# Matmuls without a reader in the TensorE waits of the five stages behind the attention block

### Which function is being tuned?

```python
x = x + _L0_xattn_ref(...)          # attention block
x = x + _L0_ffn_ref(...)            # attention block
x = x + _L1_xattn_ref(...)          # attention block
x = x + _L1_ffn_ref(_layernorm(x), ...)     # layer1_experts: 8 experts and a shared one, relu squared
x = x + _L2_xattn_ref(_layernorm(x), ...)   # layer2_attention: 3 gathered rows for each token, two heads
x = x + _L2_ffn_ref(_layernorm(x), ...)     # layer2_experts: 4 experts, each with a norm of its hidden row
x = x + _L3_xattn_ref(_layernorm(x), ...)   # layer3_attention: causal
x = x + _L3_ffn_ref(_layernorm(x), ...)     # layer3_experts: top 1 of 8 and a residual MLP

def _L1_ffn_ref(x, router_w, w_fc, w_proj, shared_fc, shared_proj):
    ...
    for e in range(E):
        out = out + _mlp(flat, w_fc[e], w_proj[e]) * combine[:, e:e + 1]
    out = out + _mlp(flat, shared_fc, shared_proj)

def _L2_ffn_ref(h, router_w, rn_g, rn_b, w1, ln_g, ln_b, w2, on_g, on_b):
    ...
    hid = jnp.einsum('bsd,edh->bseh', h, w1)
    hid = jax.nn.relu(layer_norm(hid, ln_g, ln_b))
    expert_out = jnp.einsum('bseh,ehd->bsed', hid, w2)
```

### What does the change do?

A new helper issues n matmuls of the identity with the 256 columns of a constant table. They write a PSUM bank that nothing reads before it is written again. They are placed at the head of each of the five stages, in part behind a wait for var_ready, and in layer2_attention also behind the signal of each tile's dots and behind the transposes of the first six tiles. In layer2_experts two are placed ahead of the transposes of the hidden rows, and thirteen at the end of TensorE's stream. Every other instruction stays.

```diff
--- before.py
+++ after.py
@@ -1221,6 +1221,13 @@
     link(nc.vector.tensor_tensor(comb, eq[:, 0], eq[:, 1], ALU.add))
 
 
+def keep_busy(nc, net, bank, n):
+
+
+    for _ in range(n):
+        nc.tensor.matmul(net.ps[:, bank, 0:S], net.ident[:], net.iota[:], start=True, stop=True)
+
+
 def rows_of(ap):
     return lambda t: ap[:, t, :]
 
@@ -1319,6 +1326,9 @@
                 last = nc.tensor.matmul(net.ps[:, FOLD, (2 + a) * D:(3 + a) * D], w2["v"][:, a * D:(a + 1) * D], w2["o"][:], start=True, stop=True)
             last.then_inc(folded_in, 1)
             pe.wait_ge(net.w1f_loaded, net.w1f_count)
+            keep_busy(nc, net, 4, 4)
+            pe.wait_ge(var_ready, 1)
+            keep_busy(nc, net, 4, 3)
             pe_turn_half(pe, 0)
             for g in range(G + 1):
                 if g == TURN:
@@ -1478,6 +1488,10 @@
 
         @block.tensor
         def _(pe):
+            IDLE = 7
+            keep_busy(nc, net, IDLE, 3)
+            pe.wait_ge(var_ready, 1)
+            keep_busy(nc, net, IDLE, 3)
             for j in range(halves):
                 pe.wait_ge(rows_ready, j + 1)
                 pe_turn_rows(nc, net, z, (4 + j,), turned, (j,))
@@ -1485,6 +1499,9 @@
                 for t in range(HT * j, HT * (j + 1)):
                     nc.tensor.matmul(net.ps[:, t // 2, t % 2 * 2 * D:(t % 2 + 1) * 2 * D], zT[:, t * P:(t + 1) * P], folded[:, 0:2 * D],
                                      start=True, stop=True).then_inc(queries_ready, 1)
+            for t in range(1, T):
+                pe.wait_ge(dots_done, t + 1)
+                keep_busy(nc, net, IDLE, 2)
             for j in range(halves):
                 for t in range(HT * j, HT * (j + 1)):
                     pe.wait_ge(mixed, t + 1)
@@ -1493,6 +1510,8 @@
                     for a in range(2):
                         last = nc.tensor.transpose(net.ps[:, t // 2, (t % 2 * 2 + a) * P:(t % 2 * 2 + a + 1) * P], mix[:, t, a, :], net.ident[:])
                     last.then_inc(mix_turned, 1)
+                    if t < T - 2:
+                        keep_busy(nc, net, IDLE, 2)
                 for t in range(HT * j, HT * (j + 1)):
                     pe.wait_ge(mix_copied, t // 2 + 1)
                     for a in range(2):
@@ -1611,6 +1630,9 @@
     with nc.Block() as block:
         @block.tensor
         def _(pe):
+            keep_busy(nc, net, 0, 6)
+            pe.wait_ge(var_ready, 1)
+            keep_busy(nc, net, 0, 6)
             pe.wait_ge(rows_ready, 1)
             pe_turn_rows(nc, net, z, (6, 7), turned)
             pe.wait_ge(cols_ready, halves)
@@ -1629,6 +1651,7 @@
                                         start=True, stop=True)
             last.then_inc(logits_ready, 1)
             pe.wait_ge(hid_copied, T)
+            keep_busy(nc, net, 7, 2)
             for i in range(len(jobs) + 4):
                 if i < len(jobs):
                     j, c = jobs[i]
@@ -1652,6 +1675,7 @@
                                                     hidT[:, 2 * e + c, (4 * j + t) * P:(4 * j + t + 1) * P],
                                                     net.w2f["out"][:, 2 * e + c, :], start=c == 0, stop=c == 1)
                     last.then_inc(out_ready, 1)
+            keep_busy(nc, net, 7, 13)
 
         @block.scalar
         def _(act):
@@ -1773,6 +1797,9 @@
 
         @block.tensor
         def _(pe):
+            keep_busy(nc, net, 0, 3)
+            pe.wait_ge(var_ready, 1)
+            keep_busy(nc, net, 0, 4)
             for u, (b, t) in enumerate(units):
                 if u % HT == 0:
                     pe.wait_ge(rows_ready, u // HT + 1)
@@ -1885,10 +1912,18 @@
         def _(pe):
             pe.wait_ge(w_gate, 48)
             pe.wait_ge(w_res, 32)
+            keep_busy(nc, net, 7, 3)
+            pe.wait_ge(var_ready, 1)
+            keep_busy(nc, net, 7, 7)
+            pe.wait_ge(var_ready, 2)
+            keep_busy(nc, net, 7, 4)
             for i in range(4 * HALF):
                 j, c = divmod(i, 4)
                 if i in (0, 2):
                     n = i // 2
+                    if n == 1:
+                        pe.wait_ge(var_ready, 4)
+                        keep_busy(nc, net, 7, 3)
                     pe.wait_ge(rows_ready, n + 1)
                     pe_turn_rows(nc, net, a_rows, (n,), turned, (n,))
                     pe.wait_ge(cols_ready, n + 1)
```

### Where does the old version spend its time?

How to read it: one execution, slowest core, us unless ns; L and a number is a source line. 1 busy time by engine, 2 the same in 40 slices (tenths; PEclk the granted TensorE clock), 3 DMA queues, 4 the chain that set the end, 5 groups by cost and what they waited for, 6 DMA issues and landing times. The chain is left out here.

```text
span 1107.9 us, 20192 instructions
## 1 busy us (share of the span) xinstructions
PE 955.0 (86%) x6604; PEld 690.5 (62%) x6604; DVE 683.6 (62%) x2623; ACT 596.4 (54%) x1606; POOL 315.4 (28%) x461
## 2 busy tenths in 40 slices
PE   4999997768878878999999999997999963784798
PEld 2777775435555555677777777774777743483468
DVE  2566556576667776565656655653756566886631
ACT  2877775566666766666665665662333312452322
POOL 0433335455444452122232232234000000000080
PEclk9999998889999999999999999997999986886799
DMA  8200000000000000000000600002000040000000
GB/s 282 107 2 1 2 1 1 20 1 1 2 1 1 1 2 1 1 1 1 1 2 1 246 2 1 1 2 58 1 1 1 1 171 0 1 1 22 1 1 20
DMA packets 15548, 26.71 MB, mean 24 GB/s; under 512 B 2347, under 2 KB 12630, under 8 KB 14678
## 3 DMA queue, kind: packets, MB, share of 16 engines
q1 hardware_dynamic: 14934, 23.85, 6.1%
q0 software_dynamic: 512, 1.58, 0.6%
HBM read 24.90 MB, written 0.52 MB: 23 GB/s over the span
## 5 line engine op out<-in xcount | busy, mean ns | idle before, releaser
L309 POOL TENSOR_SCALAR arena<-arena,recip 128x256 f32<-128x256 f32 (+3 forms) x384 | 199.1, 531 | 441.1 <-DVE recip L272 441.0
L244 ACT ACTIVATE arena<-arena,negmax 128x256 f32<-128x256 f32 (+3 forms) x384 | 208.6, 544 | 94.5 <-DVE negmax L289 94.1
L201 PE MATMUL ps<-ident,arena 128*128 128x128 f32 x960 | 156.6, 284 | 21.4 <-DVE arena L264 20.1
L201 PEld LDWEIGHTS ps<-ident,arena 128*128 128x128 f32 x960 | 109.7, 143 | 80.0 <-issue 68.4
L289 DVE CUSTOM_DVE_ANT_0 arena<-ps,kmask_all 128x512 f32<-128x512 f32 x128 | 87.9, 690 | 100.3 <-PE ps L189 98.6
L189 PE MATMUL ps<-arena 64*128 64x256 f32 (+2 forms) x768 | 99.1, 377 | 6.2 <-DVE negmax L289 5.6
L213 PE MATMUL ps<-arena 128*64 128x128 f32 (+1 forms) x1280 | 100.0, 295 | 0.0
L264 ACT COPY arena<-ps 128x512 f32<-128x512 f32 (+1 forms) x128 | 71.5, 558 | 49.0 <-PE ps L201 46.2
L213 PEld LDWEIGHTS ps<-arena 128*64 128x64 f32 x1280 | 71.0, 138 | 41.1 <-issue 32.3
L289 DVE CUSTOM_DVE_ANT_0 arena<-ps,mask 128x256 f32<-128x256 f32 x128 | 48.9, 421 | 68.8 <-PE ps L189 45.5
L264 DVE COPY arena<-ps 128x512 f32<-128x512 f32 (+1 forms) x128 | 83.4, 651 | 2.8 <-PE ps L201 2.7
(11 more groups left out here) (316 smaller groups left out, 1795.6 us busy)
## 6 DMA issues: line engine op xcount, KB each, us to landing
experts<-in_fc SPq DMA_DIRECT2D x1, 2304.0 KB, 10.1
experts<-in_proj SPq DMA_DIRECT2D x1, 2304.0 KB, 14.0
experts<-in_inter SPq DMA_DIRECT2D x1, 2048.0 KB, 9.8
experts<-in_output SPq DMA_DIRECT2D x1, 2048.0 KB, 14.7
arena<-in_L_ffn_wqkv SPq DMA_DIRECT2D x2, 768.0 KB
rows<-in_rows SPq DMA_DIRECT2D x1, 1090.0 KB, 6.0
arena<-in_L_xattn_Wkv SPq DMA_DIRECT2D x1, 1024.0 KB, 8.2
arena<-in_L_ffn_w SPq DMA_DIRECT2D x2, 341.0 KB
```

Of the source, the lines that this page charges most:

```text
L201: last = nc.tensor.transpose(net.ps[:, self.turn_bank + u % 2, dst:dst + P], net.probs[:, u % 4, src:src + P], net.ident[:])
L244: nc.scalar.activation(x, x, ACT.Exp, bias=net.negmax[:, u % 4, i:i + 1], scale=-1.0, accum_out=net.sums[:, u % 4, i:i + 1]).then_inc(self ...
L309: nc.gpsimd.tensor_scalar(x, x, net.recip[:, u % 4, i:i + 1], 1.0, ALU.mult, ALU.mult).then_inc(self.normed, 1)
```

### What were the times without the change?

| | |
|---|---|
| median of three runs | 1111.21 us (1109.95 to 1111.22) |
| the profiled execution | 1109.7 us, span 1107.9 us |
| TensorE matmul busy | 955.0 us, 86% of the span |
| VectorE busy | 683.6 us, 62% |
| ScalarE busy | 596.4 us, 54% |
| GpSimd busy | 315.4 us, 28% |
| mean granted TensorE clock | 0.945 of full speed |

### What was predicted before the run?

Where the change acts, TensorE was taken to lose time at the low clock after waiting for norms on VectorE and ScalarE. Gains of 2.5, 1.8, 2.5, 0.7 and 0.5 us less 2.0: 1111.2 - 6.0 = 1105.2 us, between 1100 and 1110.

### What happened to the run time?

The edit saved 0.55% of the run time.

The kernel takes 1103.9 us against 1110.0 us before, medians of six runs each; the ratio is 0.9945, with a 95% interval of 0.993 to 0.9961. That is 6.1 us less, between 4.3 and 7.8 us. A ratio given here is the recorded one; it is not always the quotient of the two medians beside it, and a gain called "by the ratio" is worked out from it. The profiled execution after took 1106.8 us, with a span of 1105.0 us and a mean granted clock of 0.972 (0.945 before).

What follows compares the result with a forecast made beforehand.

Steps and rivals of the forecast that it cites:

- The sum: All five stages: 8.0 us of gains less 2.0 us taken back, 1111.2 - 6.0 = 1105.2 us.
- First expert stage: Its head: 2.5 us gained, 2.1 from the first 16 records at the low clock plus part of transposes and router.
- Tail of the second layer's attention: End of layer2_attention: 1.8 us of low-clock time gained, less sure, as VectorE's dots and mixes bound most of it.
- Second expert stage: layer2_experts: 2.5 us gained, 1.9 from 32 records at the low clock, the rest from a second slow stretch.
- second slow stretch: At the transposes of the second expert stage: low-clock time removed, part of it hidden by VectorE; within that stage's 2.5 us.
- Third attention and last stage: layer3_attention and layer3_experts: low-clock time removed, 0.7 us in the first and 0.5 us in the second.
- Overruns: Groups outlasting their waits, and heads where dummies with gaps don't hold the clock: 2.0 us taken back.
- The way to the slower side: Clock stays at 0.50; last stage's eleven dummies take 9.9 us in about 6 us of waiting; 1114 us; slower 0.09.

### Why was the prediction right, and where its terms were off?

Main cause: at the heads of the two expert stages, 256-column matmuls without a reader (the groups, below) kept or brought TensorE's granted clock to 1.00 by the end of the wait for the layer norm, so that the first wide real matmuls ran at 2.4 GHz, where before they began at 1.2 GHz, in stages where TensorE's wide matmuls then follow one another without idle time. With these two stages' groups alone the kernel took 1104.0 us against 1109.5 us, the whole gain (ratio 0.9945, as with all of the change: 1103.9 us against 1110.0 us); with the groups of all other places and without these, 1110.2 us against 1109.5 us (0.9999). That it is the clock, and not the waits or instructions, was shown by the same matmuls with 8 columns: granted clock as before, 1110.6 us against 1109.5 us.

- **The sum.** Forecast were 8.0 us of gains less 2.0 us for overruns, 1105.2 us; measured were 6.1 us of gain, between 4.3 and 7.8 us, and 1103.9 us. The direction and the mechanism were right. That the sum met the measured gain to a tenth is in part luck: the first expert stage was put 1 us too low and the tail of the second layer's attention nearly 2 us too high.
- **First expert stage, forecast 2.5 us.** Mis-sized, too low. The 16 records of its first wide matmuls gave 2.2 us (9.34 to 7.11), as forecast, but the transposes and the router ahead of them 1.3 us more: from the folding matmuls to the first wide one it was 10.4 us and became 9.1 us. The stage fell from 140.36 to 136.81 us. With this group alone the kernel took 1105.4 us against 1110.6 us. The gain isn't there in every execution: in three of four traces with this group at full width the stage took 136.8 us, but in one the clock fell just before the wide matmuls, and it took 140.17 us; in the four other traces it took 140.4 to 140.8 us.
- **Tail of the second layer's attention, forecast 1.8 us.** This is the step that failed: the groups were to take the low clock out of the tail. With them the stage's clock rose from 0.66 to 0.96 and its length stayed, 40.12 against 40.01 us. Ahead of the tail VectorE's dots and mixes (busy for 30 of the 40 us in both) set the time: the tail began 32.3 us after the stage before it without the groups and 32.0 us with them. In the tail, where TensorE works almost without idle time, the clock fell in spite of them, its first 16 records took 3.62 us in place of 3.78 us, and two of the groups stood in the way of real transposes and held the last matmuls back by about 1.4 us, so that it took 8.1 us against 7.75 us before. Without the groups in this stage the kernel took 1103.0 us against 1109.5 us, no longer than with them, and the tail in its trace 6.6 us.
- **Second expert stage, forecast 2.5 us.** Right in size for the trace (58.68 to 56.06 us), by its wide matmuls only: 32 records fell from 16.34 to 14.00 us. The part for the second slow stretch, at the transposes of the hidden rows, did not come: 21 of them took 4.74 us before and in the kernel with only this stage's groups. That kernel took 1108.4 us against 1110.6 us, by the ratio 1.8 us of gain. Over all eight traces the stage took 55.4 to 56.5 us with its groups at full width and 57.6 to 59.4 us in the others.
- **Third attention and last stage, forecast 1.2 us.** The traces show 0.65 and 0.28 us, but with the groups of all stages but the expert ones the kernel's time didn't move (0.9999, 0.9987 to 1.0011), so nothing is left of them that it can show. Over the eight traces layer3_attention took 25.6 to 26.9 us with its groups at full width and 26.1 to 27.5 us in the others, layer3_experts 82.8 to 83.2 us with them and 83.3 to 85.2 us in the others: the 0.65 us is within what one trace differs from the next, and the last stage may have gained some tenths.
- **Overruns, forecast 2.0 us.** They exist. Beside the one in the attention's tail, in layer3_attention the seven matmuls at the head took 4.95 us and made it 12.4 us long, 1.0 us more than the 11.36 us before; in layer2_experts the head grew from 8.08 to 8.83 us. The second was won back at once, as the transposes behind it went from 1.97 to 1.04 us. In this pair of traces the three together are some 3 us, before what was won back.
- **The way to the slower side**, that the clock stays low and eleven matmuls in the last stage run 3.9 us late: not seen. There the clock rose while they ran, and TensorE's first transposes came 9.8 us after the stage before it in place of 9.4 us.

The stretch over the touched stages shows why a sum over low-clock time would have misled. At a mean clock of 0.85 over 301 us some 90 us were low ((1 - 0.85) / 0.5 x 301), and at 0.96 over 295 us some 24 us. The Trainium skill, in "TensorE: Matmul & The Clock Gate", section "Terms", puts the penalty at the throttled time times one minus the clock's share. By that rule the change would have given back an estimated 33 us, half of the 66 us. This case measured 6.1 us; the measurement decides. Two reasons can be read from the traces. Summed over stretches of 1 us, TensorE was idle for an estimated 41 us of the kernel before's low-clock time, and there a low clock costs nothing. And where TensorE was busy at the low clock, a wait for VectorE often took up what a higher clock saved: in layer2_attention, which alone holds some 24 of the 66 us, the first four matmuls of the queries fell from 3.59 to 1.99 us, and the tail began 0.3 us earlier. How the rest splits over the two reasons was not worked out.

### What carries over to other kernels?

In this kernel work without a reader paid only where three things met in the trace: the granted clock was low when real matmuls started, those matmuls followed one another without idle time, and what came behind them in the stage was bound by TensorE; here 2 of 5 stages had all three and gave the whole 6.1 us. Put such groups into real idle time only, and price each at the low clock too: a group that outlasts its wait delays the real work by the rest, 1.0 us in one head and about 1.4 us in one tail here. Where an execution's time depends on when the clock falls, compare stage by stage, and over several traces: one stage took 40.0 us in the only trace of the kernel before and 38.8 to 39.2 us in five others with the same real work.

### What did the runs show of the hardware that was not expected?

- TensorE's busy time as the profile counts it didn't tell here whether the clock holds. With 8-column matmuls TensorE was busy for 263.4 us of 301 us and the mean granted clock was 0.85; with 256-column ones it was busy for 264.1 us of 295 us and the clock was 0.96.
- The same code with the same idle times before it (1.8, 0.66 and 0.68 us) kept the clock at 1.00 in three traces and lost it in a fourth, at about 765.2 us, 0.6 us ahead of the wide matmuls. The kernel with the layer1_experts group alone took between 1103.9 and 1110.4 us in eleven executions. What decides the moment of the fall was not tried and stays open.
- Idle time needn't be long for the clock to fall. In layer2_attention of the changed kernel it was 1.00 up to 929 us and 0.51 in the microsecond behind, where the longest idle time since the dots was 1.74 us.
- The attention block, the same code in all kernels, varied by 5 us between the eight traces, almost as much as the whole gain. In the longest, that of the changed kernel, the clock was low for an estimated 38 us of the first 750 us, and in the other seven for 31 us, worked out from its mean in stretches of 50 us.
